# Second attention of a vision tower on one core: values and output products handed out over the eight turns, and the last tokens' projections moved forward

## The chip, the cores and the metric

The kernel runs on one core of a Trainium2 chip. Its time is the device time of one execution in microseconds; the median of three runs is 882.36 us (879.19, 882.36 and 883.0). One more execution was recorded by the profiler; it took 882.17 us, and its recorded instructions span 880.4 us.

## The reference, cut to what matters

A small vision tower: 16 images of 65 tokens (64 patches and a class token), width 128, four layers of attention and mixture of experts. The change touches the second attention alone, a linear attention with eight heads, causal, with the feature map elu + 1:

```
q, k = elu(x @ W_q.T) + 1, elu(x @ W_k.T) + 1        # 8 heads of 16 features
v    = x @ W_v.T                                     # 8 heads of 64
num  = causal(q k^T) v
den  = causal(q k^T) 1
out  = (num / max(den, 1e-6)) @ W_out.T ; h = h + out
```

Every matrix product is done in fp32.

## The kernel before, in words

The program is nine stages, one after the other, with a barrier between them; each engine (TensorE, ScalarE, VectorE, GpSimd, SyncE) has its own list of instructions, in the order in which the code is written, and semaphores tie them together. The second attention is `stage_attn1` (L1254). The 64 patch tokens of two images fill the 128 partitions, so the 16 images are eight pairs, and the stage is a prologue, eight turns over the pairs and an end. The 65th token of each image (`x_last`) is kept apart.

Prologue. A layer norm; then eight wide projections (128 x 512, `parts`, L1408) into the eight PSUM banks, four for each half of the images, and behind them the projections of the 16 last tokens into bank 0 (L1413). ScalarE takes the exponentials: `exps(0..3)`, `exps_last`, `exps(4..7)` (L1480 to L1484), then loads another table (L1485). VectorE makes the features `phi` of them, in the same order.

Turns. TensorE's part for pair n is: `weigh_last(n)` (products for the last tokens, 16 small matmuls of one column and four of four), `weigh(n)` (the weights by the values into banks 4 and 5), `score(n+1)` (banks 0 to 3), `values(n+4)` (the value projection of a later pair, 128 x 512, L1326) and `turn(n-1)` (four transposes of the divided heads into bank 6). VectorE's part is `invert(n)` (the denominators), `divide(n)`, `mask(n+1)`; ScalarE copies the values (`copy_values`) and the turned heads (`copy_turned`) out of PSUM. `weigh_last(n)` waits for `mask(n)`, and `invert(n)` waits for `weigh(n)`.

Turns are counted here by their pair, 0 to 7. Four values are projected ahead of the first turn (L1419) and the other four in turns 0 to 3. In turn 4 the last tokens' own products are formed (`own_products`, L1383; 8 matmuls) in bank 7, and ScalarE copies them (L1494). The output product `mix(g)` (L1394) takes two pairs at once, 128 x 256, in bank 7; `mix(0)` is in turn 5, `mix(1)` in turn 6, `mix(2)` and `mix(3)` behind the weights of turn 7, each followed by VectorE's `residual(g)` (L1560).

Each fp32 matmul of the program appears in the trace as two passes, and each pass as a weight load (PEld) and a matmul (PE); a transpose is one pass.

Of the kernel before, what the change touches and what calls it, by code (L numbers as in the profile page):

```python
# [24 lines left out]
ALU = mybir.AluOpType  # L25
# [3 lines left out]
D = 128  # L29
IMGS, GRID = 16, 8  # L30
# [1223 lines left out]
def stage_attn1(nc, core):  # L1254
# [25 lines left out]
    v_ready, v_set, products_ready, masked, num_ready, last_ready, den_set, divided, o_turned, vec_set = map(  # L1280
        sem, ["v_ready", "v_set", "products_ready", "masked", "num_ready", "last_ready", "den_set", "divided", "o_turned",
              "vec_set"])
    own_set, own_ready, own_copied, last_steps, vec_last_set, out_ready, out_last, h_added = map(
        sem, ["own_set", "own_ready", "own_copied", "last_steps", "vec_last_set", "out_ready", "out_last", "h_added"])
    n0 = core.norms
    core.norms += NC_
    old = core.h
# [1 line left out]
    wq = AT["a1_wq"][0]  # L1289
    PCH = [(0, 22 * IMGS), (22 * IMGS, 22 * IMGS), (44 * IMGS, 21 * IMGS)]  # L1290
    parts = [(s, c) for c in range(2) for s in range(SLOT)]
    BY_ACT = [True, False, True, False, True, True, False, True]
    V_BANK = [4, 5, 6, 7, 7, 7, 7, 7]
    T_BANK, SPARE = 6, 7
    NUM_AT, DEN_AT = 144, 176
    h_img = core.h[:].rearrange("p (i s) -> p i s", s=POS)

    def half(a):
# [11 lines left out]
    with nc.Block() as block:  # L1310
# [8 lines left out]
        @block.tensor  # L1319
        def _(pe):  # L1320
            def values(n):
                if n < 4:
                    pe.wait_ge(phi_set, n + 5)
                else:
                    pe.wait_ge(v_set, n)
                nc.tensor.matmul(core.bank[V_BANK[n]], x[:, n * D:(n + 1) * D], core.w("a1_wv"),  # L1326
                                 start=True, stop=True).then_inc(v_ready, 1)
# [32 lines left out]
            def weigh(n):  # L1360
                if n >= 1:
                    pe.wait_ge(divided, n)
                else:
                    pe.wait_ge(v_set, 2)
                for h in range(HEADS):
                    for a in range(2):
                        mm = nc.tensor.matmul(core.bank[4 + h // 4][half(a), h % 4 * VW:(h % 4 + 1) * VW],
                                              weights[n % 2][half(a), h, 0:Q], v[half(a), n, h, :], start=True, stop=True)
                        if h == HEADS - 1:
                            mm.then_inc(num_ready, 1)  # L1370

            def turn(n):
                pe.wait_ge(divided, n + 1)
                if n >= 1:
                    pe.wait_ge(vec_set, n)
                else:
                    pe.wait_ge(v_set, 3)
                for p in range(HP1):
                    mm = nc.tensor.transpose(core.bank[T_BANK][:, p * D:(p + 1) * D],
                                             o[n % 2][:, 2 * p:2 * p + 2, :].rearrange("p h d -> p (h d)"), core.w("ident"))  # L1380
                mm.then_inc(o_turned, 1)

            def own_products():  # L1383
                pe.wait_ge(own_set, 1)
                pe.wait_ge(v_set, PAIRS1)
                for p in range(HP1):
                    nc.tensor.matmul(core.bank[SPARE][:, p * IMGS:(p + 1) * IMGS],
                                     core.w("a1_own")[:, p % 2 * D:(p % 2 + 1) * D], own[:, p // 2, :], start=True, stop=True)
                for p in range(HP1):
                    mm = nc.tensor.matmul(core.bank[SPARE][:, (HP1 + p) * IMGS:(HP1 + p + 1) * IMGS],  # L1390
                                          core.w("a1_wv")[:, p * D:(p + 1) * D], x_last[:], start=True, stop=True)
                mm.then_inc(own_ready, 1)

            def mix(g):  # L1394
                pe.wait_ge(vec_set, 2 * g + 2)
                if g == 0:
                    pe.wait_ge(own_copied, 1)
                else:
                    pe.wait_ge(h_added, g)
                for p in range(HP1):  # L1400
                    mm = nc.tensor.matmul(core.bank[SPARE][:, 0:4 * Q], core.w("a1_wo")[:, p * D:(p + 1) * D],
                                          vec[:, p, g * 4 * Q:(g + 1) * 4 * Q], start=(p == 0), stop=(p == HP1 - 1))
                mm.then_inc(out_ready, 1)

            pe.wait_ge(core.small_loaded[3], 16)
            ln_pe(core, pe, n0, old, lambda c: None, first=True, ch=PCH)
            pe.wait_ge(core.ln_normed, n0 + NC_)
            for n, (s, c) in enumerate(parts):  # L1408
                nc.tensor.matmul(core.bank[n], core.small[:, wq + s * D:wq + (s + 1) * D], x[:, c * 512:(c + 1) * 512],
                                 start=True, stop=True).then_inc(proj_ready, 1)  # L1410
            pe.wait_ge(phi_set, 1)
            for s in range(SLOT):
                mm = nc.tensor.matmul(core.bank[0][:, s * IMGS:(s + 1) * IMGS], core.small[:, wq + s * D:wq + (s + 1) * D],  # L1413
                                      x_last[:], start=True, stop=True)
            mm.then_inc(proj_last, 1)
            pe.wait_ge(phi_set, 4)
            pe.wait_ge(phi_last_set, 1)
            score(0)
            for n in range(4):  # L1419
                values(n)  # L1420
            for n in range(1, PAIRS1):
                weigh_last(n - 1)
                weigh(n - 1)
                score(n)
                if n + 3 < PAIRS1:
                    values(n + 3)
                if n == 5:
                    own_products()
                if n >= 2:
                    turn(n - 2)  # L1430
                if n == 6:
                    mix(0)
                if n == 7:
                    mix(1)
            weigh_last(PAIRS1 - 1)
            weigh(PAIRS1 - 1)
            turn(PAIRS1 - 2)
            mix(2)
# [6 lines left out]
            mix(3)  # L1445

        @block.scalar
        def _(act):
# [18 lines left out]
            def copy_values(n):  # L1467
                act.wait_ge(v_ready, n + 1)
                nc.scalar.copy(v[:, n, :, 0:DH], core.bank[V_BANK[n]].rearrange("p (h d) -> p h d", h=HEADS)
                               ).then_inc(v_set, 1)  # L1470
# [16 lines left out]
            for n in range(4):  # L1487
                copy_values(n)
            for n in range(1, PAIRS1):
                if n + 3 < PAIRS1:  # L1490
                    copy_values(n + 3)
                if n == 5:
                    act.wait_ge(own_ready, 1)
                    nc.scalar.copy(own_v[:].rearrange("q k p i -> q (k p i)"), core.bank[SPARE][:, 0:2 * HP1 * IMGS]  # L1494
                                   ).then_inc(own_copied, 1)
                if n >= 2:
                    copy_turned(n - 2)
            copy_turned(PAIRS1 - 2)
# [3 lines left out]
        def _(dve):  # L1502
# [39 lines left out]
            def invert(n):  # L1542
                dve.wait_ge(num_ready, 2 * n + 2)
                if n >= 2:
                    dve.wait_ge(divided, n - 1)
                d = den[n % 2][:]
                nc.vector.tensor_scalar(d.rearrange("p (t k) -> p t k", t=2).unsqueeze(3), num()[:, :, :, DH:VW], 1e-6, None,
                                        ALU.max).then_inc(den_set, 1)
                dve.wait_ge(den_set, 2 * n + 1)
                nc.vector.reciprocal(d, d).then_inc(den_set, 1)  # L1550
# [9 lines left out]
            def residual(g):  # L1560
                dve.wait_ge(out_ready, g + 1)
                if g == 0:
                    dve.wait_ge(reordered, 1)
                h = h_img[:, 4 * g:4 * g + 4, 0:Q]
                nc.vector.tensor_tensor(h, h, core.bank[SPARE][:, 0:4 * Q].rearrange("p (i j) -> p i j", j=Q),
                                        ALU.add).then_inc(h_added, 1)

            def divide_last():
                dve.wait_ge(last_ready, 4 * PAIRS1)
# [23 lines left out]
                if n == 5:  # L1593
                    mask(0)
            for n in range(1, PAIRS1):
                invert(n - 1)
                divide(n - 1)
                mask(n)
                if n == 6:
                    residual(0)  # L1600
                    dve.wait_ge(own_copied, 1)
                    step(nc.vector.tensor_tensor(own_v[:, 1], own_v[:, 1], own_v[:, 0], ALU.mult))
                if n == 7:
                    residual(1)
            invert(PAIRS1 - 1)
            divide(PAIRS1 - 1)
            divide_last()
            residual(2)
# [3 lines left out]
            residual(3)  # L1612
    st.close()


# [1474 lines left out]
```

## Time and profile before

| what | value |
|---|---|
| median of three runs | 882.36 us |
| profiled execution | 882.17 us, span 880.4 us |
| TensorE busy | 669.0 us (76% of the span) |
| VectorE, ScalarE, GpSimd busy | 336.8, 312.2, 278.8 us |
| mean granted clock of TensorE | 0.825 of full speed |
| second attention, first to last instruction | 409.3 to 470.1 us |

The stage is 61 us of 880, some 7% of the whole. A clock of 1.00 is 2.4 GHz and one of 0.50 is 1.2 GHz. In the timeline, a line is a merged run of like instructions: start, length, engine, line of the kernel, output and inputs, count, and in brackets how long the engine had been idle and what released it.

### The profile page before, as it was taken

What the parts mean: (1) busy time and instruction counts of PE and PEld (TensorE: products, weight loads), DVE (VectorE), ACT (ScalarE), POOL (GpSimd) and SP (SyncE); (2) the same over time, 40 slices, a digit from 0 to 9 for tenths busy, and PEclk for the clock granted to TensorE, in tenths of its full rate; (3) what the DMA queues carried; (4) which work ended last, traced back from release to release, by engine and by line L of the source; (5) the groups of instructions that cost most, each with busy time, mean ns of one, the idle gap of its engine ahead of it and who ended that gap; (6) DMA issues with size and microseconds to landing.
All of it is one profiled execution on the core that took longest, in us unless ns stands there. A gap on an engine that the chain in (4) does not pass through costs nothing. (4 is left out here: it accounts for less than half of the span.)

```text
span 880.4 us, 19236 instructions
## 1 busy us (share of the span) xinstructions
PE 669.0 (76%) x6835; PEld 509.0 (58%) x6835; DVE 336.8 (38%) x875; ACT 312.2 (35%) x745; POOL 278.8 (32%) x289
## 2 busy tenths in 40 slices
PE   0987878819999999464897499378857977794886
PEld 0434456406899998332586399245535854462775
DVE  0003542484222222221444422135444433757564
ACT  0035331512456566122514156145331213422341
POOL 0000000134776537752000550724107453002750
PEclk9999876955899999577988599679576995987898
DMA  8920000014599995100000786100017920006670
GB/s 255 333 82 2 3 4 3 1 39 178 195 364 360 349 329 181 41 6 0 3 3 1 240 280 219 45 10 2 1 43 230 293 75 25 0 23 250 208 213 26
DMA packets 60314, 108.17 MB, mean 123 GB/s; under 512 B 8580, under 2 KB 37060, under 8 KB 59476
## 3 DMA queue, kind: packets, MB, share of 16 engines
q1 hardware_dynamic: 53076, 93.48, 31.8%
q0 software_dynamic: 7168, 13.72, 5.2%
q8 instruction: 48, 0.79, 0.4%
q14 instruction: 22, 0.18, 0.1%
HBM read 92.90 MB, written 14.26 MB: 122 GB/s over the span
## 5 line engine op out<-in xcount | busy, mean ns | idle before, releaser
L562 PE MATMUL banks<-f_xTt,f_w 128*128 128x128 f32 x1152 | 160.8, 285 | 6.9 <-DVE f_sums L2899 6.9
L542 POOL DMA_INDIRECT f_rows<-z_rows,f_ids x144 | 136.7, 949 | 83.0 <-PE banks L554 40.0
L562 PEld LDWEIGHTS banks<-f_xTt,f_w 128*128 128x128 f32 x1152 | 146.3, 199 | 11.9 <-issue 9.9
L609 ACT ACTIVATE f_hid<-banks,f_w 128x128 f32<-128x128 f32 x352 | 100.7, 369 | 79.1 <-PE banks L562 79.1
L571 PE MATMUL banks<-f_w,f_hid 128*128 128x128 f32 x800 | 109.8, 279 | 1.3 <-DVE f_hid L2726 0.8
L571 PEld LDWEIGHTS banks<-f_w,f_hid 128*128 128x128 f32 x800 | 99.2, 194 | 4.7 <-issue 3.7
L704 POOL DMA_INDIRECT f_got<-y_rows,f_slot_i x80 | 78.4, 981 | 66.6 <-DMA y_rows<-f_y 43.1
L637 DVE COPY f_y<-banks 128x128 f32<-128x128 f32 x112 | 32.7, 292 | 144.1 <-PE banks L571 138.4
L422 POOL TENSOR_TENSOR f_tile_hot<-f_tile_hot,token_h 104x640 f16<-104x640 f16 (+2 forms) x10 | 20.2, 2040 | 163.2 <-DVE f_tile_hot L462 163.0
L620 ACT ACTIVATE f_silu<-banks 128x512 f32<-128x512 f32 (+1 forms) x56 | 28.3, 506 | 80.1 <-PE banks L562 80.1
L742 PE MATMUL banks<-small,f_summed 104*128 104x104 f32 x80 | 23.9, 449 | 37.6 <-DVE f_summed L726 36.7
L631 DVE COPY f_xTt<-banks 128x128 f32<-128x128 f32 x144 | 40.8, 284 | 29.7 <-PE banks L554 27.3
L554 PE MATMUL banks<-small,f_rows 128*128 128x128 f32 x144 | 41.2, 286 | 9.8 <-DMA f_rows<-z_rows,f_ids 6.5
L742 PEld LDWEIGHTS banks<-small,f_summed 104*128 104x128 f32 x80 | 18.5, 317 | 44.1 <-DVE f_summed L726 38.8
L806 PE MATMUL banks<-tok_first,small 128*128 128x512 f32 x48 | 24.1, 664 | 20.4 <-DMA tok_other<-in_blocks 20.4
L177 ACT ACTIVATE sq<-banks 128x346 f32<-128x346 f32 (+3 forms) x33 | 15.2, 460 | 67.0 <-PE banks L164 65.3
L2314 POOL TENSOR_TENSOR hT<-hT,xT 128x1040 f32<-128x1040 f32 x1 | 2.4, 2392 | 106.3 <-DVE xT L213 106.3
L554 PEld LDWEIGHTS banks<-small,f_rows 128*128 128x128 f32 x144 | 21.3, 148 | 14.2 <-DMA f_rows<-z_rows,f_ids 8.1
L806 PEld LDWEIGHTS banks<-tok_first,small 128*128 128x128 f32 x48 | 10.2, 214 | 33.3 <-issue 33.3
L2899 DVE TENSOR_REDUCE f_sums<-f_silu 128x512 f32 (+1 forms) x32 | 22.0, 688 | 11.6 <-ACT f_silu L620 11.1
L236 PE MATMUL banks<-small 128*128 128x512 f32 x42 | 24.5, 727 | 0.6 <-ACT rstd L2435 0.6
L164 PE MATMUL banks<-zT,small 128*128 128x346 f32 (+1 forms) x42 | 17.8, 569 | 8.6 <-PEq L91 7.8
(441 smaller groups left out, 1105.0 us busy)
## 6 DMA issues: line engine op xcount, KB each, us to landing
f_w<-in_f_experts SPq DMA_DIRECT2D x88, 514.0 KB, 5.5
f_w<-in_f_experts SPq DMA_DIRECT2D x24, 384.0 KB
f_w<-in_f_w SPq DMA_DIRECT2D x32, 256.0 KB
y_rows<-f_y SPq DMA_DIRECT2D x112, 64.0 KB
y_rows<-zero SPq DMA_DIRECT2D x1, 4096.0 KB, 27.0
f_down<-in_f_w SPq DMA_DIRECT2D x1, 4096.0 KB
f_rows<-z_rows,f_ids POOLq DMA_INDIRECT x144
z_rows<-f_ztok SPq DMA_DIRECT2D x4, 520.0 KB
```

The lines of the kernel that those rows point to most:

```text
L236: core.nc.tensor.matmul(core.bank[bank][:, :], core.w("ident"), core.small[:, 0:512], start=True, stop=True)
L542: pool.indirect_dma_start(r.rows[j % r.ring][:], None, core.z_rows, bass.IndirectOffsetOnAxis(ap=r.ids[:, j:j + 1], axis=0)).then_inc(r.ro ...
L554: nc.tensor.transpose(core.bank[b % 2][:, 0:SLOTS], r.rows[b % ring][:], core.w("ident")).then_inc(r.turned, 1)
L562: mm = nc.tensor.matmul(core.bank[2 + b % 2][:, m * SLOTS:(m + 1) * SLOTS], r.w[b % UN][:, m * D:(m + 1) * D], r.xT[b % 2][:], start=True, ...
L571: mm = nc.tensor.matmul(core.bank[4 + b % 2][:, 0:D], r.hid[b % 2][:, m, :], r.w[b % UN][:, (up + m) * D:(up + m + 1) * D], start=(m == 0) ...
L609: nc.scalar.activation(r.hid[b % 2][:, m, :], core.bank[2 + b % 2][:, m * SLOTS:(m + 1) * SLOTS], func, bias=r.w[b][:, 2 * r.hm * D + m:2 ...
L620: core.nc.scalar.activation(silu[b % 2][:], core.bank[2 + b % 2][:, 0:n], ACT.Silu).then_inc(silu_ready, 1)
L631: nc.vector.tensor_copy(r.xT[b % 2][:], core.bank[b % 2][:, 0:SLOTS]).then_inc(r.xT_copied, 1)
L637: nc.vector.tensor_copy(r.y[b % YB][:], core.bank[4 + b % 2][:, 0:D]).then_inc(r.y_out, 1)
L704: pool.indirect_dma_start(cb.got[v][i][:], None, r.y_rows, bass.IndirectOffsetOnAxis(ap=r.slot_i[:, at:at + 1], axis=0)).then_inc(cb.got_l ...
L742: nc.tensor.matmul(out, cb.summed[q % 4][:], core.w("ident", TW)[:, 0:TW], start=bias is None, stop=bias is None or i % 4 == 3 or i == TIL ...
L806: mm = nc.tensor.matmul(core.bank[6 + q][:, 0:half], core.w("tok_w")[:, n * D:(n + 1) * D], src[:, rows, cols, :], start=(n == 0), stop=(n ...
```

## The change

Only two values are projected ahead of the first turn; turn n then projects those of pair n+2 (`values(n + 1)` in the loop's count, which is one ahead of the pair). The output product takes one pair at a time (128 x 128), and stands inside `weigh(n)`, between `weigh_last(n)` and the weights, for the pair n-2; its result lies in bank 4 beside the numerators (from column `SIDE`), and VectorE adds it between `invert(n)` and `divide(n)`. The last tokens' own products move from turn 4 to turn 1, into bank 5, and VectorE copies them in place of ScalarE. The projections of the last tokens stand behind the fifth wide projection and no longer behind the eighth.

```diff
-    V_BANK = [4, 5, 6, 7, 7, 7, 7, 7]
+    V_BANK = [4, 5, 7, 7, 7, 7, 7, 7]
+    SIDE = 4 * VW
...
             def weigh(n):
                 if n >= 1:
                     pe.wait_ge(divided, n)
                 else:
                     pe.wait_ge(v_set, 2)
+                if n == 1:
+                    own_products()
+                if n >= 2:
+                    mix(n - 2, core.bank[4][:, SIDE:SIDE + D])
...
+            def mix(n, out):
+                pe.wait_ge(vec_set, n + 1)
                 for p in range(HP1):
-                    mm = nc.tensor.matmul(core.bank[SPARE][:, 0:4 * Q], core.w("a1_wo")[:, p * D:(p + 1) * D],
-                                          vec[:, p, g * 4 * Q:(g + 1) * 4 * Q], start=(p == 0), stop=(p == HP1 - 1))
+                    mm = nc.tensor.matmul(out, core.w("a1_wo")[:, p * D:(p + 1) * D], vec[:, p, n * D:(n + 1) * D],
+                                          start=(p == 0), stop=(p == HP1 - 1))
                 mm.then_inc(out_ready, 1)
...
             for n, (s, c) in enumerate(parts):
+                if n == 5:
+                    pe.wait_ge(phi_set, 1)
+                    for k in range(SLOT):
+                        mm = nc.tensor.matmul(core.bank[0][:, k * IMGS:(k + 1) * IMGS],
+                                              core.small[:, wq + k * D:wq + (k + 1) * D], x_last[:], start=True, stop=True)
+                    mm.then_inc(proj_last, 1)
...
-            for n in range(4):
+            for n in range(2):
                 values(n)
             for n in range(1, PAIRS1):
                 weigh_last(n - 1)
                 weigh(n - 1)
                 score(n)
-                if n + 3 < PAIRS1:
-                    values(n + 3)
-                if n == 5:
-                    own_products()
+                if n + 1 < PAIRS1:
+                    values(n + 1)
                 if n >= 2:
                     turn(n - 2)
-                if n == 6:
-                    mix(0)
-                if n == 7:
-                    mix(1)
...
+            def pair(n):
+                invert(n)
+                if n == 1:
+                    step(nc.vector.tensor_copy(own_v[:].rearrange("q k p i -> q (k p i)"), core.bank[5][:, SIDE:SIDE + D]))
+                if n >= 2:
+                    residual(n - 2, core.bank[4][:, SIDE:SIDE + D])
+                divide(n)
```

TensorE's list at the start of the stage, first before and then with the change (`a_x` the tokens, `a_x_last` the last ones, `a_phi` the features, `a_v` the values, `a_vec` the turned heads; matmuls of the program, before they are split into passes):

```order
L1409 MATMUL banks<-a_x,small 128x512 x8
L1413 MATMUL banks<-a_x_last,small 128x16 x4
L1337 MATMUL banks<-a_phi 64x65 x16
L1326 MATMUL banks<-small,a_x 128x512 x4
L1350 MATMUL banks<-a_weights,a_v 64x1 x16
```

```order
L1416 MATMUL banks<-a_x,small 128x512 x5
L1413 MATMUL banks<-a_x_last,small 128x16 x4
L1416 MATMUL banks<-a_x,small 128x512 x3
L1340 MATMUL banks<-a_phi 64x65 x16
L1329 MATMUL banks<-small,a_x 128x512 x2
L1353 MATMUL banks<-a_weights,a_v 64x1 x16
```

The last tokens' projections have moved ahead of three wide ones, and two of the four value projections have gone from in front of the first turn.

TensorE's list from the transposes of one turn to those of the next, in the middle of the loop, before and with the change:

```order
L1350 MATMUL banks<-a_weights,a_v 64x1 x16
L1355 MATMUL banks<-a_weights,small 64x4 x4
L1367 MATMUL banks<-a_v,a_weights 64x65 x16
L1337 MATMUL banks<-a_phi 64x65 x16
L1326 MATMUL banks<-small,a_x 128x512
L1379 MATMUL banks<-small,a_o 128x128 x4
```

```order
L1353 MATMUL banks<-a_weights,a_v 64x1 x16
L1358 MATMUL banks<-a_weights,small 64x4 x4
L1402 MATMUL banks<-a_vec,small 128x128 x4
L1374 MATMUL banks<-a_v,a_weights 64x65 x16
L1340 MATMUL banks<-a_phi 64x65 x16
L1329 MATMUL banks<-small,a_x 128x512
L1386 MATMUL banks<-small,a_o 128x128 x4
```

The four matmuls of the output product now stand in front of the weights by the values, in the turns of pairs 2 to 7.

## Rows read from the trace of the kernel before

**Rows 1.** Head of the page.

```profile
span 880.4 us, 19236 instructions
```

**Rows 2.** Windows: stretch, length, busy PE, PEld, DVE, ACT, POOL; clock; DMA.

```profile
425.90:429.40 3.50, 3.07 (x4) 1.46 (x5) 3.09 (x6) 3.48 (x6) 0.00 (x0) 0.51 0.00 0
...
432.00:446.40 14.40, 14.02 (x452) 10.54 (x444) 6.67 (x16) 3.77 (x8) 0.00 (x0) 1.00 0.01 3
446.40:449.80 3.40, 3.40 (x95) 3.26 (x90) 1.67 (x4) 0.16 (x1) 0.00 (x0) 1.00 0.02 5
449.80:456.70 6.90, 6.90 (x117) 6.06 (x117) 1.67 (x4) 1.44 (x3) 0.00 (x0) 0.51 0.01 2
```

**Rows 3.** Timeline, prologue to the first weights: start, length, engine, instructions.

```profile
416.02 7.13 PE L1409 MATMUL banks<-a_x,small 128*128 128x512 f32 x16 [1.50 <-DVE a_x_last L1586]
...
422.99 0.96 PE L1413 MATMUL banks<-a_x_last,small 128*128 128x16 f32 x8
...
423.99 0.22 ACT L1464 ACTIVATE a_low_last<-banks 128x64 f32<-128x64 f32 x1 [3.43 <-PE banks L1413]
...
429.41 1.07 ACT L1469 COPY a_v<-banks 128x512 f32<-128x512 f32 x2
...
432.01 1.03 PEld L1367 LDWEIGHTS banks<-a_v,a_weights 64*64 64x64 f32 x32
```

**Rows 4.** Timeline, one turn at full clock.

```profile
438.63 0.56 PEld L1350 LDWEIGHTS banks<-a_weights,a_v 64*64 64x64 f32 x32 [0.18 <-DVE a_weights L1534]
...
439.21 1.03 PEld L1367 LDWEIGHTS banks<-a_v,a_weights 64*64 64x64 f32 x32
...
440.44 0.17 DVE L1547 TENSOR_SCALAR a_den<-banks 128x8 f32<-128x8 f32 x1 [1.86 <-PE banks L1367]
440.64 0.20 DVE L1550 RECIPROCAL a_den<-a_den 128x8 f32<-128x8 f32 x1
...
440.88 0.69 DVE L1556 TENSOR_TENSOR a_o<-banks,a_den 128x512 f32<-128x512 f32 x1
...
442.23 0.56 PEld L1350 LDWEIGHTS banks<-a_weights,a_v 64*64 64x64 f32 x32 [0.18 <-DVE a_weights L1534]
...
442.38 0.59 ACT L1474 COPY a_vec<-banks 128x512 f32<-128x512 f32 x1
```

**Rows 5.** Timeline: 128 x 128 passes of an earlier stage, own products, an output product.

```profile
229.82 1.06 PE L571 MATMUL banks<-f_w,f_hid 128*128 128x128 f32 x8
230.71 0.27 PE L554 MATMUL banks<-small,f_rows 128*128 128x128 f32 x1
...
447.92 0.97 PEld L1387 LDWEIGHTS banks<-a_own,small 128*128 128x128 f32 x8
...
460.25 1.60 PEld L1401 LDWEIGHTS banks<-a_vec,small 128*128 128x128 f32 x8
...
462.18 0.56 PEld L1350 LDWEIGHTS banks<-a_weights,a_v 64*64 64x64 f32 x32 [0.33 <-issue]
```

**Rows 6.** Timeline, a residual and the next VectorE instruction.

```profile
457.88 0.42 DVE L1565 TENSOR_TENSOR zT<-zT,banks 128x256 f32<-128x256 f32 x1 [2.32 <-PE banks L1401]
458.22 0.22 DVE L1602 TENSOR_TENSOR a_own_v<-a_own_v 128x64 f32<-128x64 f32 x1
```

**Rows 7.** Timeline, a turn's loads at half clock.

```profile
450.69 0.95 PEld L1350 LDWEIGHTS banks<-a_weights,a_v 64*64 64x64 f32 x32 [0.33 <-issue]
...
451.71 1.87 PEld L1367 LDWEIGHTS banks<-a_v,a_weights 64*64 64x64 f32 x32
```

**Rows 8.** Timeline, last weights to the end of the stage.

```profile
462.76 1.03 PEld L1367 LDWEIGHTS banks<-a_v,a_weights 64*64 64x64 f32 x32
...
464.43 0.69 DVE L1556 TENSOR_TENSOR a_o<-banks,a_den 128x512 f32<-128x512 f32 x1
...
466.43 0.27 DVE L1574 TENSOR_TENSOR a_vec_last<-a_last_num,a_last_den 128x64 f32<-128x64 f32 x1
...
469.67 0.42 DVE L1565 TENSOR_TENSOR zT<-zT,banks 128x256 f32<-128x256 f32 x1 [1.64 <-PE banks L1401]
```

More of the change, by code:

```diff
@@ L1282, in stage_attn1 @@
               "vec_set"])
-    own_set, own_ready, own_copied, last_steps, vec_last_set, out_ready, out_last, h_added = map(
-        sem, ["own_set", "own_ready", "own_copied", "last_steps", "vec_last_set", "out_ready", "out_last", "h_added"])
+    own_set, last_steps, vec_last_set, out_ready, out_last, h_added = map(
+        sem, ["own_set", "last_steps", "vec_last_set", "out_ready", "out_last", "h_added"])
     n0 = core.norms
@@ L1321, in values @@
             def values(n):
-                if n < 4:
+                if n < 2:
                     pe.wait_ge(phi_set, n + 5)
+                elif n == 2:
+                    pe.wait_ge(phi_set, len(parts))
                 else:
@@ L1376, in turn @@
                 else:
-                    pe.wait_ge(v_set, 3)
+                    pe.wait_ge(phi_set, len(parts))
                 for p in range(HP1):
@@ L1384, in own_products @@
                 pe.wait_ge(own_set, 1)
-                pe.wait_ge(v_set, PAIRS1)
                 for p in range(HP1):
-                    nc.tensor.matmul(core.bank[SPARE][:, p * IMGS:(p + 1) * IMGS],
+                    nc.tensor.matmul(core.bank[5][:, SIDE + p * IMGS:SIDE + (p + 1) * IMGS],
                                      core.w("a1_own")[:, p % 2 * D:(p % 2 + 1) * D], own[:, p // 2, :], start=True, stop=True)
                 for p in range(HP1):
[L1390 to L1399, printed above, removed]
+                    nc.tensor.matmul(core.bank[5][:, SIDE + (HP1 + p) * IMGS:SIDE + (HP1 + p + 1) * IMGS],
+                                     core.w("a1_wv")[:, p * D:(p + 1) * D], x_last[:], start=True, stop=True)
+            def mix(n, out):
+                pe.wait_ge(vec_set, n + 1)
                 for p in range(HP1):
-                    mm = nc.tensor.matmul(core.bank[SPARE][:, 0:4 * Q], core.w("a1_wo")[:, p * D:(p + 1) * D],
-                                          vec[:, p, g * 4 * Q:(g + 1) * 4 * Q], start=(p == 0), stop=(p == HP1 - 1))
+                    mm = nc.tensor.matmul(out, core.w("a1_wo")[:, p * D:(p + 1) * D], vec[:, p, n * D:(n + 1) * D],
+                                          start=(p == 0), stop=(p == HP1 - 1))
                 mm.then_inc(out_ready, 1)
@@ L1408, in _ @@
             for n, (s, c) in enumerate(parts):
+                if n == 5:
[4 more added lines that the diff above has]
+                    mm.then_inc(proj_last, 1)
                 nc.tensor.matmul(core.bank[n], core.small[:, wq + s * D:wq + (s + 1) * D], x[:, c * 512:(c + 1) * 512],
                                  start=True, stop=True).then_inc(proj_ready, 1)
[L1411 to L1415, printed above, removed]
             pe.wait_ge(phi_set, 4)
@@ L1437, in _ @@
             turn(PAIRS1 - 2)
-            mix(2)
+            pe.wait_ge(v_set, PAIRS1)
+            mix(PAIRS1 - 2, core.bank[SPARE][:, 0:D])
             turn(PAIRS1 - 1)
@@ L1444, in _ @@
             mm.then_inc(out_last, 1)
-            mix(3)
+            mix(PAIRS1 - 1, core.bank[4][:, SIDE:SIDE + D])
         @block.scalar
@@ L1486, in _ @@
             act.wait_ge(ones_set, 1)
-            for n in range(4):
+            for n in range(2):
                 copy_values(n)
             for n in range(1, PAIRS1):
[L1490 to L1495, printed above, removed]
+                if n + 1 < PAIRS1:
+                    copy_values(n + 1)
                 if n >= 2:
@@ L1558, in divide, with residual @@
                                         ALU.mult).then_inc(divided, 1)
-            def residual(g):
-                dve.wait_ge(out_ready, g + 1)
-                if g == 0:
+            def residual(n, src):
+                dve.wait_ge(out_ready, n + 1)
+                if n == 0:
                     dve.wait_ge(reordered, 1)
-                h = h_img[:, 4 * g:4 * g + 4, 0:Q]
-                nc.vector.tensor_tensor(h, h, core.bank[SPARE][:, 0:4 * Q].rearrange("p (i j) -> p i j", j=Q),
-                                        ALU.add).then_inc(h_added, 1)
+                h = h_img[:, 2 * n:2 * n + 2, 0:Q]
+                nc.vector.tensor_tensor(h, h, src.rearrange("p (i j) -> p i j", j=Q), ALU.add).then_inc(h_added, 1)
+            def pair(n):
[5 more added lines that the diff above has]
+                divide(n)
             def divide_last():
@@ L1595, in _ @@
             for n in range(1, PAIRS1):
-                invert(n - 1)
-                divide(n - 1)
+                pair(n - 1)
                 mask(n)
-                if n == 6:
-                    residual(0)
-                    dve.wait_ge(own_copied, 1)
+                if n == 2:
                     step(nc.vector.tensor_tensor(own_v[:, 1], own_v[:, 1], own_v[:, 0], ALU.mult))
[L1603 to L1606, printed above, removed]
+            pair(PAIRS1 - 1)
             divide_last()
-            residual(2)
+            residual(PAIRS1 - 2, core.bank[SPARE][:, 0:D])
             dve.wait_ge(out_last, 1)
@@ L1611, in _ @@
             nc.vector.tensor_tensor(h, h, core.bank[5][:, 0:IMGS].unsqueeze(2), ALU.add).then_inc(h_added, 1)
-            residual(3)
+            residual(PAIRS1 - 1, core.bank[4][:, SIDE:SIDE + D])
     st.close()
```

## The prediction

> **What bounds the kernel now.** The head of the page gives the span, 880.4 us [rows 1]; the profiled execution took 882.17, so 1.77 us lie around the span, and it stands 0.19 below the median of 882.36. The change touches one stage of some 61 us, so I read that stage alone: first the windows, for the clock, then the timeline, for what waits for what.
>
> The windows show one stretch of 3.5 us at half clock (0.51) ahead of the first turn, the loop at full clock through its first four turns, and 6.9 us at half clock in turns 4 and 5 [rows 2]. That second fall came behind a stretch in which TensorE was busy 3.40 of 3.40 us, but only with the 64-wide matmuls of the turn and the 16-column own products; turns that held a 512-wide value projection did not lose the clock [rows 2].
>
> The timeline shows the prologue's chain: the eight wide projections, the last tokens' ones, then ScalarE. ScalarE had been idle 3.43 us when the last tokens' exponentials began at 423.99 [rows 3]. Everything behind them on ScalarE (four exponential groups, a table load, the copies of the values) hangs on that start; the first copy of a value is at 429.41 and the first weights load at 432.01 [rows 3].
>
> A turn takes 3.60 us (438.63 to 442.23) [rows 4]. Its ring: 0.58 from the first load of weigh_last to the first load of weigh (439.21), 1.23 to invert (440.44), 0.44 to divide (440.88), 1.35 for divide, mask and the way back to TensorE (442.23). While VectorE has its half, TensorE does score, values and turn, and just fills the time: it waits 0.18 [rows 4]. So both engines are on the ring, and what is put between weigh_last and weigh is paid in full.
>
> **The prologue.** The wide passes come each 0.436 us ((422.99 - 416.02) / 16) [rows 3]. Ten of them end at 420.38; the eight narrow passes take 0.96, so the last tokens are done at 421.34 and ScalarE takes them at 421.38, 2.61 earlier than 423.99. The last three wide ones still end where they did, since only the order changes: at 424.0, and ScalarE reaches the last of them at about 424.3, so it doesn't catch up with TensorE. The copies start at 429.41 - 2.61 = 426.80; one copy takes 0.59 and two 1.07 [rows 3]. Weigh_last(0) needs one copy (427.44), weigh(0) two (427.9, or 427.44 + 0.58 = 428.02 by TensorE). Against 432.01 that is **3.99 us earlier**: 2.61 from ScalarE's start, the rest because TensorE no longer has two more value projections in front. The two left (four passes, 1.74 us) end near 426.2, ahead of the first copy.
>
> **The turns.** Turn 0 keeps its 3.60. Turn 1 gets the own products: sixteen passes with eight in 0.97 [rows 5], so 1.8 us, and about 0.3 for the change between full and 64-wide loads (the first 64-wide load behind an output product came after 0.33 idle [rows 5]); 2.1 us, all on the ring. Before, they stood under VectorE's half of turn 4, in a stretch that had lost the clock.
>
> Turns 2 to 7 get eight passes of 128 x 128. Eight such passes take 0.89 in the expert stage (229.82 to 230.71) [rows 5]. The wait at the change of load width adds between nothing and the 0.33 of [rows 5]; the passes are half as wide here, so I take 0.28. That is 1.17 a turn, bounds 0.89 and 1.22. The residual of 128 columns lies between 0.22 (64 columns) and 0.42 (256) by itself [rows 6]. On the ring it costs less: the instruction behind a residual starts 0.08 before its end, and between reciprocal and divide there is a wait (440.64 to 440.88 for 0.20 of work [rows 4]) that it fills. Bounds 0 and 0.3; I take 0.10, nearer to the overlap shown. The copy of the turned heads is done 0.74 behind the next weigh_last load (442.38 + 0.59 - 442.23) [rows 4]; that load itself comes 0.10 later now, and the output product wants the copy at 0.58 or more, so this new wait costs under 0.1. Weights, score and mask queue behind it, but it is too short to matter. A turn becomes 3.60 + 1.17 + 0.10 = 4.87.
>
> Weigh(1) then starts at 428.02 + 3.60 + 2.1 = 433.7, weigh(7) at 433.7 + 6 x 4.87 = 462.9. Before it was 462.76 [rows 8]: **the whole start is spent on the turns.**
>
> **The end.** Before, from weigh(7) to the last residual's end: 470.09 - 462.76 = 7.33 [rows 8]. Now: divide 1.67 behind weigh(7) as before (464.43), plus 0.10; its last-token chain 2.27 more (to 466.70) [rows 8]; eight 16-column passes 0.9; the last output product 1.17; a residual 0.3. Sum 6.5. The output product of pair 6 lies under the last-token chain. So the stage ends at 462.9 + 6.5 = 469.4, **0.7 us before 470.09**, at full clock throughout.
>
> **The clock.** The 6.9 us of turns 4 and 5 at half clock are gone in this sum: the 3.60 of a turn is that of full clock, and turns 2 to 5 now hold a value projection and an output product each. In return there are 3.5 us between the second and the third value projection, and nearly 5 between the third and the fourth, with nothing wide, and the own products among them: much like the stretch ahead of the fall in [rows 2]. I expect one low stretch there as long as the shorter one of [rows 2], 3.5 us. At half clock the 0.58 of weigh_last is 1.02 (450.69 to 451.71), and the weigh loads take 1.87 for 1.03 [rows 7]; so of 3.5 us at most 1.7 is lost, a little under half, and nothing if it falls on projections under VectorE's half. I take 1.2. Sum: -0.7 + 1.2 = +0.5, 882.7 on the profiled execution, 882.9 on the median. I forecast 882.8: no change.
>
> The Trainium skill, page "TensorE: Matmul & The Clock Gate", section "Why this matters for your kernels", tells another story: mid-kernel drops come from idle gaps between bursts of matmuls. No run here shows what a gap alone does; the trace's fall behind 3.40 busy us of 3.40 speaks against it as the only cause. By the rule no fall would come in the turns, and the time would be that of the first rival below.
>
> **Rivals.**
> 1. The clock stays up through the turns. For it: each turn from 2 on is denser than the four that kept it. Against: the thin stretch in turns 0 and 1. 882.17 - 0.7 = 881.5.
> 2. The low clock comes back: in turns 0 and 1, again in turn 7 (no value projection) and in the next stage's first matmuls, or through the middle turns. Each low stretch costs up to 1.7 on the ring; two give 882.2 - 0.7 + 3.4 = 884.9, three 886.6. From three on it is slower by over 0.5%. For it: 4.87 us of turn hold only 1.8 us of wide passes (0.87 of values and 0.89), and turn 6, without values, waits 1.1 (0.87 + 0.18 + 0.10). Against: each kept turn before held but 0.87.
> 3. The output product hides better than taken: 0.89 a turn and no residual. Six turns then save 6 x 0.38 = 2.3: 882.2 - 0.7 - 2.3 = 879.2. For it: eight passes back to back elsewhere; against: the 0.33 wait.
> 4. The earlier last tokens bring nothing, because ScalarE or VectorE waits elsewhere in the prologue: 2.6 of the 3.99 is lost, 882.2 - 0.7 + 2.6 = 884.1, or 885.3 with the low stretch. For it: a chain over three engines; against: ScalarE was idle 3.43 us just there.
>
> **How the numbers follow.** Forecast 0.45, rival 1 0.20, rival 2 0.20, rival 3 0.09, rival 4 0.06. A change within 0.5% (4.4 us) can't be told from none with this kernel; its three runs lie 3.8 us apart. Faster than 877.95 needs rival 3 with the clock up and a low median as well: 0.08, most of rival 3's share. Slower than 886.8 is the half of rival 2 with three stretches or more: 0.10. The rest, 0.82, is no change. The range goes from rival 3 to two or three low stretches, with half the runs' spread at the ends: 878.6 to 886.8.
>
> **What would show it.** First weights of the stage within 0.3 of 12.0 us behind the first wide projection (it was 16.0); turns 2 to 6 of 4.7 to 5.0 us; invert to divide 0.5 to 0.6 in them; the end of the last residual within 1.5 us of the 54.1 that it stood behind the first wide projection; a clock of 1.00 in the middle turns and one stretch of 0.5 in the first two. Wrong would be a turn under 4.4 or over 5.5, half clock in several turns, or a first weights load later than 14 us.

## The result and the profile after

The changed kernel takes 887.01 us (median of 14 runs, 881.39 to 892.08), the kernel before 880.52 in as many (878.58 to 884.95): the ratio is 1.0064, 95% interval 1.0039 to 1.0090. It is slower by 0.64%, just past the 0.5% that the forecast took as its bound, and the interval reaches to both sides of that. The forecast was no change, 882.8, with a range up to 886.8. It was worked out on three runs of the kernel before with a median of 882.36, which is 1.84 us above that of the 14 runs.

The profiled execution took 881.39 us, the shortest of the 14. That matters below: its profile shows the changed kernel at its best. Its head answers to [rows 1]:

```profile
span 879.6 us, 19308 instructions
```

The windows of the stage after, in the columns of [rows 2]: prologue and turn 0, turn 1, turns 2 to 5, the rest, and the first matmuls of the next stage.

```profile
424.00:432.30 8.30, 6.76 (x163) 4.50 (x158) 4.32 (x9) 4.03 (x7) 0.00 (x0) 1.00 0.02 4
432.30:439.10 6.80, 6.80 (x79) 5.38 (x79) 1.96 (x6) 0.21 (x1) 0.00 (x0) 0.50 0.00 0
439.10:461.00 21.90, 21.54 (x523) 16.97 (x521) 6.92 (x20) 5.25 (x10) 0.00 (x0) 1.00 0.02 4
461.00:472.30 11.30, 9.26 (x181) 8.07 (x180) 4.91 (x17) 1.76 (x3) 0.00 (x0) 1.00 0.01 1
473.30:476.50 3.20, 3.14 (x6) 1.96 (x7) 0.25 (x3) 0.91 (x2) 0.00 (x0) 0.50 0.00 0
```

The stretch at half clock in front of the first turn and the one in turns 4 and 5 are gone; a new one of 6.8 us covers most of turn 1, from the middle of the own products to just ahead of turn 2, with TensorE busy all the time.

A stage is measured below from the first pass of its layer norm to the first of the next stage's, here before and then after: 61.9 and 64.4 us.

```profile
409.32 3.45 PE L164 MATMUL banks<-hT,small 128*128 128x352 f32 x6 [10.81 <-PEq L91]
...
471.23 1.99 PE L164 MATMUL banks<-zT,small 128*128 128x348 f32 x6 [1.60 <-PEq L91]
```

```profile
408.95 3.38 PE L164 MATMUL banks<-hT,small 128*128 128x352 f32 x6 [10.81 <-PEq L91]
...
473.36 3.60 PE L164 MATMUL banks<-zT,small 128*128 128x348 f32 x6 [1.45 <-PEq L91]
```

The timeline after, from the first wide projection to the weights of turn 3, answers to [rows 3]:

```profile
415.58 4.56 PE L1416 MATMUL banks<-a_x,small 128*128 128x512 f32 x10 [1.50 <-DVE a_x_last L1586]
...
419.98 0.96 PE L1413 MATMUL banks<-a_x_last,small 128*128 128x16 f32 x8
...
420.98 0.22 ACT L1461 ACTIVATE a_low_last<-banks 128x64 f32<-128x64 f32 x1 [0.85 <-PE banks L1413]
...
426.40 1.07 ACT L1466 COPY a_v<-banks 128x512 f32<-128x512 f32 x2
...
427.68 1.06 PEld L1374 LDWEIGHTS banks<-a_v,a_weights 64*64 64x64 f32 x32
...
434.18 1.81 PEld L1374 LDWEIGHTS banks<-a_v,a_weights 64*64 64x64 f32 x32
...
441.29 1.01 PEld L1374 LDWEIGHTS banks<-a_v,a_weights 64*64 64x64 f32 x32
...
446.22 1.01 PEld L1374 LDWEIGHTS banks<-a_v,a_weights 64*64 64x64 f32 x32
```

The first weights load stands 12.10 us behind the first wide projection (16.0 before). From weigh(0) to weigh(2) it is 13.61 us, where the sum at full clock has 10.57; from weigh(2) on a turn takes 4.93.

One turn after, from an output product to the next weights, answers to [rows 4]:

```profile
445.13 0.97 PEld L1402 LDWEIGHTS banks<-a_vec,small 128*128 128x128 f32 x8
...
446.22 1.01 PEld L1374 LDWEIGHTS banks<-a_v,a_weights 64*64 64x64 f32 x32
...
447.45 0.17 DVE L1540 TENSOR_SCALAR a_den<-banks 128x8 f32<-128x8 f32 x1 [3.10 <-PE banks L1374]
...
447.77 0.24 DVE L1558 TENSOR_TENSOR zT<-zT,banks 128x128 f32<-128x128 f32 x1
447.92 0.68 DVE L1549 TENSOR_TENSOR a_o<-banks,a_den 128x512 f32<-128x512 f32 x1
...
449.26 0.56 PEld L1353 LDWEIGHTS banks<-a_weights,a_v 64*64 64x64 f32 x32 [0.21 <-DVE a_weights L1527]
...
449.37 0.59 ACT L1471 COPY a_vec<-banks 128x512 f32<-128x512 f32 x1
...
450.07 0.97 PEld L1402 LDWEIGHTS banks<-a_vec,small 128*128 128x128 f32 x8
```

The output product holds the ring for 1.09 us (445.13 to 446.22), and begins 0.81 behind the first load of weigh_last (449.26 to 450.07) where weigh began after 0.58; it starts just behind the copy's end (449.96). The residual costs nearly nothing: invert to divide is 0.47, and was 0.44 before.

The end, which answers to [rows 8]:

```profile
465.85 1.01 PEld L1374 LDWEIGHTS banks<-a_v,a_weights 64*64 64x64 f32 x32
...
471.95 0.29 DVE L1558 TENSOR_TENSOR zT<-zT,banks 128x128 f32<-128x128 f32 x1 [0.80 <-PE banks L1402]
```

From the last weights to the end it is 6.39 us (7.33 before).

### The profile page after: what moved, and what is told of

It is laid out like the page before. It is cut to its first block and busy times, and to the rows that moved or that the text cites. A ratio compares the mean times of both kernels' runs of the same rounds, so it can differ in the third digit from the quotient of the medians.

```text
span 879.6 us, 19308 instructions
## 1 busy us (share of the span) xinstructions
PE 661.3 (75%) x6867; PEld 504.1 (57%) x6867; DVE 335.8 (38%) x880; ACT 311.8 (35%) x744; POOL 278.7 (32%) x289
## 5 line engine op out<-in xcount | busy, mean ns | idle before, releaser
L562 PE MATMUL banks<-f_xTt,f_w 128*128 128x128 f32 x1152 | 158.6, 283 | 8.1 <-DVE f_sums L2893 8.1
L554 PE MATMUL banks<-small,f_rows 128*128 128x128 f32 x144 | 41.3, 287 | 10.8 <-DMA f_rows<-z_rows,f_ids 8.2
L806 PE MATMUL banks<-tok_first,small 128*128 128x512 f32 x48 | 23.8, 657 | 20.5 <-DMA tok_other<-in_blocks 20.5
L236 PE MATMUL banks<-small 128*128 128x512 f32 x42 | 24.3, 721 | 0.6 <-ACT rstd L2429 0.6
```

The costliest lines, as they stand in the source:

```text
L554: nc.tensor.transpose(core.bank[b % 2][:, 0:SLOTS], r.rows[b % ring][:], core.w("ident")).then_inc(r.turned, 1)
L562: mm = nc.tensor.matmul(core.bank[2 + b % 2][:, m * SLOTS:(m + 1) * SLOTS], r.w[b % UN][:, m * D:(m + 1) * D], r.xT[b % 2][:], start=True, ...
L806: mm = nc.tensor.matmul(core.bank[6 + q][:, 0:half], core.w("tok_w")[:, n * D:(n + 1) * D], src[:, rows, cols, :], start=(n == 0), stop=(n ...
```

## The experiments

Three theories. A: the new order has a stretch in turns 0 to 2 that is thin, with own products and 64-wide matmuls and little wide work; TensorE loses its clock there, for a length that differs between executions. B: the loss is the work put on the ring of a turn, at any clock. C: it lies in later stages. Times of timed runs are medians beside the kernel before on the same chip, ratios those on record with their 95% interval. A ratio is not exactly the quotient of the two medians (for e2_own_early it is 1.0025, and the quotient 0.9999), so little hangs on differences of 0.3% or less. A run is called by the first part of its label below.

**The prologue alone (e1_front).** The kernel before, with one part of the change:

```diff
             for n, (s, c) in enumerate(parts):
+                if n == 5:
+                    pe.wait_ge(phi_set, 1)
+                    for k in range(SLOT):
+                        mm = nc.tensor.matmul(core.bank[0][:, k * IMGS:(k + 1) * IMGS],
+                                              core.small[:, wq + k * D:wq + (k + 1) * D], x_last[:], start=True, stop=True)
+                    mm.then_inc(proj_last, 1)
...
-            pe.wait_ge(phi_set, 1)
-            for s in range(SLOT):
-                mm = nc.tensor.matmul(core.bank[0][:, s * IMGS:(s + 1) * IMGS], core.small[:, wq + s * D:wq + (s + 1) * D],
-                                      x_last[:], start=True, stop=True)
-            mm.then_inc(proj_last, 1)
```

> The kernel before with one part of the change alone: the last tokens' projections behind the fifth wide one. Values, own products and output products stand as before. Theory A (TensorE's clock: the changed order has thin stretches in the first turns and a thin end, loses the clock there and in the next stage's layer norm, in some executions more than in others): this part has no thin stretch of its own, so it keeps its gain, the 2.6 us of ScalarE's earlier start and some 0.9 us because the four value projections ahead of the turns follow wide work without a gap: 877 us where the kernel before takes 880.5. Theory B (work on the ring of a turn: narrow output products and own products between weigh_last and weigh, at any clock): the same 877. Theory C (what is lost lies in later stages, which react to a stage that ends at another time): within 1 us of the kernel before, or slower.

876.87 us, before 881.98; ratio 0.9948 (0.9922 to 0.9974). The gain of the prologue is real and is kept, which speaks against C: a stage that ends earlier (58.9 us to the next layer norm, 61.9 before) makes the program shorter, by no less than that. Its low stretch in turns 4 and 5 is that of before; the shorter one ahead of the first turn is gone (the clock is 1.00 from 413.9 to 447.9):

```profile
447.90:454.70 6.80, 6.80 (x119) 6.22 (x119) 1.75 (x5) 0.96 (x3) 0.00 (x0) 0.50 0.01 2
```

**Own products off turn 1 (e2_own_early).**

```diff
             for n in range(2):
                 values(n)
+            own_products()
...
-                if n == 1:
-                    own_products()
```

The products go into bank 2 and ScalarE copies them, so VectorE's copy leaves turn 1 as well; the rest of the edit is the semaphores for that.

> The changed kernel with the last tokens' own products moved off turn 1: they stand behind the two value projections, where TensorE waits 1.2 us for the first copy, in bank 2, and ScalarE copies them as it did before. Theory A: the stretch in turns 0 to 2 is no longer thin enough to lose the clock, so besides the 1.3 us net of own products off the ring (2.1 less some 0.8 in front of the first turn) the 2.9 us of half clock in the profile go: 4 us less than the changed kernel, 883 for 887, with a clock of 1.00 from 424 to 460 us of the span. Theory B: 1.3 us less, 885.7, and the half clock falls elsewhere or stays. Theory C: no change from 887.

881.91 us, before 881.98; ratio 1.0025 (0.9993 to 1.0057). That is 0.39% or 3.4 us below the changed kernel's 1.0064, nearer to A's 4 than to B's 1.3, but uncertain by 0.41%, so that B is not excluded by this run. A had expected full clock throughout; there was one short stretch. The clock still fell, and it did so after 13.24 us in which TensorE was never idle:

```profile
415.96:429.20 13.24, 13.24 (x138) 8.08 (x140) 7.32 (x13) 10.43 (x20) 0.29 (x1) 1.00 0.01 2
429.20:432.60 3.40, 3.40 (x54) 1.66 (x49) 1.66 (x4) 0.00 (x0) 0.00 (x0) 0.50 0.00 0
```

**Own products early, output products wide and late (b1).** The kernel above, and:

```diff
-                if n >= 2:
-                    mix(n - 2, core.bank[4][:, SIDE:SIDE + D])
...
+                if n == 7:
+                    pe.wait_ge(v_set, PAIRS1)
+                    mix(0)
...
             turn(PAIRS1 - 2)
-            pe.wait_ge(v_set, PAIRS1)
-            mix(PAIRS1 - 2, core.bank[SPARE][:, 0:D])
+            mix(1)
+            mix(2)
             turn(PAIRS1 - 1)
```

A `mix` takes two pairs, 256 columns, in banks 7 and 3 by turns; `mix(3)` closes the stage.

> The changed kernel with own products as in the run before this one, and the output products two pairs at a time (256 columns) outside the ring: the first in the last turn beside score and the transposes, two behind the last weights, one at the end, in banks 7 and 3 by turns. Value projections stay spread over the turns. Theory B: turns of 3.6 us (as in the kernel before) from a first weights load near 12.8 us behind the first wide projection, so the stage ends some 6 us earlier than in the kernel before: 874.5 us. Theory A: the same or better if the clock stays up, as every turn but the last holds a value projection; up to 2 us worse if turn 6, without one, loses it. Theory C: 880 or more.

876.21 us, before 881.98; ratio 0.9933 (0.9909 to 0.9957). It beats both kernels. The stage, from its layer norm to that of the next, takes 56.4 us (before 61.9, changed 64.4). A second profile (b1_again) shows the same short low stretch, and none in the turns behind it:

> The version with own products early and output products late, a second profile. Theory A: at most 3.5 us at half clock in turns 0 to 2, stage of 56 to 58 us to the next layer norm (56.4 in the first). Theory B: 56.4 in every execution.

```profile
430.80:434.20 3.40, 3.40 (x56) 1.66 (x52) 1.67 (x4) 0.01 (x1) 0.00 (x0) 0.51 0.00 0
434.20:457.10 22.90, 22.90 (x705) 18.01 (x706) 10.12 (x25) 6.53 (x12) 0.00 (x0) 1.00 0.02 4
```

That execution took 876.34 us, its stage 56.2.

**Output products late, own products on the ring (e7_mix_late).** b1 with `own_products()` back in `weigh(1)`.

> The changed kernel with one part undone: output products two pairs at a time (256 columns) outside the ring, one in the last turn and three behind the last weights, as in the run b1; own products stay on the ring in turn 1. The per-pair output products cost 6 turns x 1.3 us (4.93 for 3.60), less what the wide ones cost at the end, 3.5 us: stage 4.3 us shorter than in the changed kernel. Theory B: b1 plus 1.3 us, 877.5. Theory A: b1 plus 1.3 plus 3 us of half clock in turns 1 and 2, 880.5, with half clock in the profile there.

880.43 us, before 882.49; ratio 0.9979 (0.9955 to 1.0003). A's number, 3 us above B's. The profiled execution was the longest of the 12, of 885.3 us span, with 23.8 us at half clock:

```profile
430.90:454.70 23.80, 23.80 (x375) 18.05 (x375) 6.63 (x18) 2.93 (x5) 0.00 (x0) 0.50 0.01 2
```

With e2, b1 and the changed kernel this makes a square. Own products on the ring cost 0.46% without the narrow output products (0.9933 to 0.9979) and 0.39% with them (1.0025 to 1.0064); narrow output products cost 0.92% and 0.85%. These differences are uncertain by 0.34, 0.41, 0.40 and 0.35%, in this order. The narrow output products are a loss in either row. The own products are one by the first row and by both rows together (0.43%, uncertain by 0.27%), and not by the second alone. Within that the two are additive. B's price for the own products, 1.3 us or 0.15%, lies just below what both rows allow; by times alone A is favoured and not shown.

**One more wide matmul in turn 1 (e4_warm).**

```diff
                 if n == 1:
                     own_products()
+                    pe.wait_ge(phi_set, len(parts))
+                    keep_warm(core, pe, T_BANK, 1)
```

> The changed kernel with one more 128 x 512 matmul (two passes, result not used) in turn 1 between the own products and the weights. It is 0.9 us more work, on the ring, with 0.3 for the change of load width at most. Theory A: it fills the thin stretch, the clock stays up in turns 1 and 2 in more of the executions, and the 2.9 us of half clock there go: 885.5 us or less where the changed kernel takes 887, although it does more. Theory B: 1 us slower, 888. Theory C: no difference.

887.23 us, before 881.98; ratio 1.0075 (1.0047 to 1.0102). A expected a gain and there was none. The clock had fallen at about 430, in turn 0, before the added matmul (L236) was reached, and also before the own products (L1395):

```profile
429.90:440.10 10.20, 10.20 (x113) 7.05 (x112) 1.67 (x4) 0.59 (x1) 0.00 (x0) 0.51 0.01 2
```

```profile
433.68 1.89 PE L1395 MATMUL banks<-a_own,small 128*128 128x16 f32 x8
...
437.12 2.05 PE L236 MATMUL banks<-small 128*128 128x512 f32 x2
```

**Three of them (e8_warm3).** The one above, one in front of the first turn and one behind the values of turn 0, both where TensorE waited for others.

> The changed kernel with three 128 x 512 matmuls (two passes each, results not used): one in front of the first turn and one behind the value projection of turn 0, both where TensorE waits for others, and one on the ring in turn 1 between own products and weights. Some 1.2 to 1.5 us more work on the path at full clock. Theory A: no stretch of turns 0 to 2 is left thin, the clock stays at 1.00 from the prologue to turn 3, the way from the weights of turn 0 to those of turn 2 takes 12 us (13.6 in the profile of the changed kernel, which does less), and the time is 885. Theory B: 1.5 us slower, 888.5, as in the run with one such matmul.

882.72 us, before 882.49; ratio 1.0025 (1.0001 to 1.0049): 0.39% less than the changed kernel, uncertain by 0.35%, although it does the same and three matmuls more. Beside e5 below, the changed kernel with one matmul at its end on the same chip (1.0043), the difference is 0.18%, uncertain by 0.37%. So a gain is likely and not shown. Both profiled executions, of 888.44 and 884.38 us, were longer than the median. In the first the clock fell for 3.3 us from 438.0, and again at the start of turn 7:

```profile
438.00:441.30 3.30, 3.30 (x52) 2.09 (x58) 0.14 (x1) 0.00 (x0) 0.00 (x0) 0.50 0.00 0
...
468.70:472.00 3.30, 3.30 (x38) 3.08 (x39) 0.00 (x0) 0.00 (x0) 0.00 (x0) 0.50 0.02 5
```

A second profile (e8_again) had it up through the turns:

> The changed kernel with the three added wide matmuls, a second profile. Theory A: less than 7 us at half clock in turns 0 to 2 (3.3 in its first profile), 12 to 13.5 us from the weights of turn 0 to those of turn 2. If it shows 10 us or more at half clock there, the added matmuls do not hold the clock, and its smaller median is not explained.

```profile
430.33 1.06 PEld L1375 LDWEIGHTS banks<-a_v,a_weights 64*64 64x64 f32 x32
...
437.32 1.01 PEld L1375 LDWEIGHTS banks<-a_v,a_weights 64*64 64x64 f32 x32 [0.76 <-issue]
...
442.27 1.01 PEld L1375 LDWEIGHTS banks<-a_v,a_weights 64*64 64x64 f32 x32
```

```profile
430.30:442.30 12.00, 11.89 (x263) 8.71 (x257) 3.62 (x10) 1.66 (x3) 0.00 (x0) 1.00 0.02 4
```

From weigh(0) to weigh(2) it is 11.94 us. By an estimate from the load of the added matmul (436.26) to the next weights (437.32), some 1.1 of them are that matmul: 10.8, so the sum's 10.57 holds at full clock within 0.3.

**A wide matmul at the end of the stage (e5_warm_end).** One `keep_warm` behind the last output product.

> The changed kernel with one 128 x 512 matmul (two passes, result not used) behind the last output product, where TensorE otherwise waits for the last residual and the barrier. Theory A: the next stage's layer norm, which took 3.60 us for its first six passes at half clock in the profile (1.99 in that of the kernel before), runs at full clock in more of the executions: 1 us less than the changed kernel, 886 for 887; at worst 0.4 us more where the barrier waits for it. Theory B: 0.4 us more.

887.00 us, before 882.49; ratio 1.0043 (1.0015 to 1.0071), which overlaps that of the changed kernel: no effect shown, so nothing says that the median pays for the slow layer norm of the next stage. Up to that matmul its turns are those of the changed kernel, and its profile has their long low stretch once more, with 17.15 us from weigh(0) to weigh(2):

```profile
432.10:449.10 17.00, 17.00 (x228) 13.37 (x230) 3.62 (x10) 1.76 (x3) 0.00 (x0) 0.50 0.01 2
```

**The changed kernel twice more (a2_again, a3_again).**

> The changed kernel once more, for a second profile of it. Theory A (TensorE's clock): half clock again somewhere in turns 0 to 2, but at another place than 432 to 439 us, so that the way from the weights of turn 0 to those of turn 2 takes another time than the 13.6 us of the first profile, between 10.6 (full clock) and some 16; turns 2 to 6 again 4.9 us each. Theory B (work on the ring alone): 13.6 us again, since the work is the same.

> The changed kernel, a third profile. Theory A (the clock falls in turns 0 to 2 in every execution, for a length that differs): half clock for 7 to 17 us there, 13.6 to 17.1 us from the weights of turn 0 to those of turn 2, and turns 3 to 6 of 4.9 us. Theory B (work alone): the same 13.6 as in the first profile, which the second already missed with 17.1.

892.03 and 889.27 us. Both had half clock from turn 0 into turn 2, for 17 us; the loads of turns 0 to 3 in the second profile, then its own products, its window and that of the third:

```profile
431.22 1.06 PEld L1374 LDWEIGHTS banks<-a_v,a_weights 64*64 64x64 f32 x32
...
439.73 1.81 PEld L1374 LDWEIGHTS banks<-a_v,a_weights 64*64 64x64 f32 x32
...
448.36 1.52 PEld L1374 LDWEIGHTS banks<-a_v,a_weights 64*64 64x64 f32 x32 [0.22 <-issue]
...
453.80 1.01 PEld L1374 LDWEIGHTS banks<-a_v,a_weights 64*64 64x64 f32 x32
```

```profile
436.20 1.89 PE L1393 MATMUL banks<-a_own,small 128*128 128x16 f32 x8
437.93 1.87 PE L1396 MATMUL banks<-a_x_last,small 128*128 128x16 f32 x8
```

```profile
432.30:449.40 17.10, 17.10 (x233) 13.42 (x229) 3.62 (x10) 1.76 (x3) 0.00 (x0) 0.50 0.01 2
```

```profile
429.50:446.50 17.00, 17.00 (x229) 13.36 (x230) 3.62 (x10) 1.76 (x3) 0.00 (x0) 0.50 0.01 2
```

From weigh(0) to weigh(2) 17.14 us in the one, 17.12 in the other (428.30 to 445.42): the same program, 3.5 more than in the first profile. B, which has one number for it, falls as a full account. But A's account of the start falls too: the clock fell in turn 0, some 4 us ahead of the own products, here as in e4, e5 and e7. Only in the first profile (432.3) did it fall among them. What the own products have to do with is the length: the six profiles with them on the ring and no fill in the gaps show 6.8 to 23.8 us of half clock, and the three with them ahead of the turns (e2, b1, b1_again) 3.4 each.

**The kernel before once more (before_again).**

> The kernel before, a second profile. Theory A: its thin stretch is turns 4 and 5, which hold no value projection, so half clock again begins there, for 7 us or more, and the turns 0 to 3 stay at 3.6 us; the stage takes 60 to 64 us from its layer norm to that of the next stage (61.9 in the first profile). If its low stretch were as long as 17 us in this execution, the two kernels would be alike in it, and the difference of 5 to 6 us between their medians would need another cause.

873.85 us, below all the runs of it told above but one, at 873.0. The thin turns 4 and 5 kept the clock this time, against A's expectation:

```profile
431.50:448.50 17.00, 16.62 (x476) 11.61 (x475) 6.86 (x17) 5.83 (x11) 0.00 (x0) 1.00 0.02 4
448.50:457.40 8.90, 8.90 (x255) 7.97 (x251) 3.75 (x10) 1.67 (x4) 0.00 (x0) 1.00 0.02 4
```

So the kernel before does not lose the clock in its turns every time: 6.9 us in one profile and none in the other. The changed kernel lost it in all three of its own, and in e5. These are few profiles, but they point to a change in both how often the fall comes and how long it lasts. The stage took 59.1 us here, 2.9 less than in the first profile; the rest of the 8 us between the two executions lies in other stages.

## Why the prediction was right or wrong

**The prologue was right.** ScalarE took the last tokens 5.40 us behind the first wide projection (420.98 - 415.58; 7.97 before, so 2.57 earlier, forecast 2.61); the first weights came at 12.10 (forecast 12.0). The move of the last tokens alone (e1) is worth 0.52%. Rival 4 is out.

**The turns were right**, 4.93 us for 4.87. The output product was under-priced by 0.15 (0.81 + 1.09 - 0.58 = 1.32 for 1.17, the wait for the copy being in it), the residual over-priced (0.03 for 0.10). Rival 3 is out. That the start is spent on the turns holds: weigh(7) stands 50.27 us behind the first wide projection in the first profile, 3.0 of which are half clock, and 46.74 in the kernel before. The end was right: 6.39 for 6.5 (the terms listed there add up to 6.41). Two of the signs were missed: the last residual ended 56.66 us behind the first wide projection, 2.6 and not at most 1.5 from 54.1, and invert to divide was 0.47, just under its 0.5. The lower end of the range, 878.6, does not come out of its own recipe either: 879.2 less half of 3.8 is 877.3.

**The sum set work against a low stretch that does not always come.** The 46.74 of the kernel before hold 3.1 us of its own half clock (11.95 from weigh(4) to weigh(6), 446.40 to 458.35, against 8.87 in before_again). The sum took these as gone for good, and so reached 0.7 us less. Where neither kernel loses its clock in the turns, the changed stage is the longer one by an estimated 2.3 us: 64.4 less 3.0 of half clock, against 59.1 in before_again. So part of the 6.5 us between the medians is work on the ring, as theory B has it.

**The clock was mis-sized, and this is the step that failed.** The sum had "one low stretch there as long as the shorter one" and took 1.2 us for it. The place was right; the length was 6.8 us in the shortest execution and 17 in the two others, and the price 13.61 - 10.57 = 3.0 us and 17.14 - 10.57 = 6.6. With 6.6 for 1.2 the forecast would have been 888.2, by the median of 887.0. The stage tells the same: 64.4 us in the first profile and 68.5 in both of the others, after 61.9 and 59.1 before. The bound "at most 1.7" came from taking the length of the row that was at hand for the length of the effect. The row for the longer one, 6.9 us, stood in the same group. It was the nearer one, since it came right behind the same own products: in turn 4 these began at 447.92 [rows 5], and the clock was full up to 449.80 [rows 2]. The prediction read them in one place as standing in a stretch that had already lost the clock, which is wrong. At full clock they take 1.8 us (434.48 to 436.29 in e8_again), as forecast; at half clock 3.5 (436.20 to 439.73 in a2_again).

Rival 2 is thus what happened, by another road: one stretch in turns 0 to 2, a long one in two profiles of three, not several in turn 7 and the next stage (only the first profile of three had the slow layer norm). It had 0.20, and slower by over 0.5% had 0.10.

**The rule of the Trainium skill** (page "TensorE: Matmul & The Clock Gate", section "Why this matters for your kernels", drops come from idle gaps between bursts) would have had no fall in the turns. The traces do not agree: in e2 the clock fell behind 13.24 us in which TensorE was busy 13.24, so a gap is not needed, and in a2_again it stayed at half through 17.10 us of which TensorE was busy 17.10. Gaps may still have a part. Two of the three matmuls of e8 fill idle time, and its profiles show 3.3 and 0 us of half clock in turns 0 to 2; e4, which fills none, shows 10.2. No run separates the filled gaps from the added wide work.

**What stays open:** why TensorE loses its clock in turn 0, and why it stays low longer with the own products on the ring; that the stretch is thin of wide work is not shown to be the reason, since before_again kept the clock in its thin turns and e4's added wide matmul brought no gain. The price of the narrow output products is uncertain too: 0.85 to 0.92% would be 7.5 to 8 us, while the medians of e2 and b1, taken on one chip, differ by 5.7 (881.91 and 876.21), and their stages by 4.6 in the profiles (61.0 and 56.4). And the time behind the stage varies by itself, 406.2 to 409.5 us in the changed kernel's three profiles, 409.2 and 401.8 in the two of the kernel before, so that a part of C of a few us is not excluded.

## What to carry to other kernels

Before work is moved from under another engine's half of a loop onto the ring itself, count what it costs at both clocks: the same own products took 1.8 us at one and 3.5 at the other, and cost the kernel some 0.43% (uncertain by 0.27%) in turn 1 over their place ahead of the first turn. When a clock term decides, don't price it from one profile, and don't book the absence of a low stretch as a gain from one either; take two or three, since here the changed kernel showed 7 or 17 us of half clock at the same place, and the kernel before 7 or none. Spreading and splitting work is not a gain by itself; the parts that paid were the earlier projections and wide products outside the ring.

## What the runs showed of the hardware that was not expected

- TensorE can fall to 1.2 GHz out of unbroken work: in e2 behind 13.24 us in which it was busy 13.24.
- Half clock can last: 17 us, and 23.8 in one profile, with TensorE busy all the while.
- More work need not be more time: with three added 128 x 512 matmuls the median was 882.7 us for 887.0. That TensorE's clock is the reason is not shown, as the two profiles of it were of longer executions.
- Executions of one kernel differ by 10.7 us (881.39 to 892.08) in the changed kernel, with mean granted clocks of 0.833 and 0.823 in the shortest and the longest.
